# Softmax of the third phase: exponentials per head from PSUM on ScalarE, normalization on ScalarE and VectorE

**Trace summary.** How to read it: one execution, slowest core, us unless ns; L and a number is a source line. 1 busy time by engine, 2 the same in 40 slices (tenths; PEclk the granted TensorE clock), 3 DMA queues, 4 the chain that set the end, 5 groups by cost and what they waited for, 6 DMA issues and landing times. The chain is left out here.

```text
span 2265.0 us, 27104 instructions
## 1 busy us (share of the span) xinstructions
PE 2049.4 (90%) x9072; PEld 1624.4 (72%) x9072; DVE 1550.4 (68%) x2357; ACT 1008.9 (45%) x1401; POOL 294.4 (13%) x177
## 2 busy tenths in 40 slices
PE   5999999989999978999999999999579888988876
PEld 4777777777777766787787877877457666766654
DVE  7989798888989755554455454544377877776753
ACT  7667677676767744222222222322243333233321
POOL 0000000000000000001001010010123333333332
PEclk8999999999999998999999999999789999999977
DMA  3242424334342555151341422513401210112111
GB/s 150 80 162 93 168 97 173 130 118 157 126 158 97 195 184 192 48 168 65 102 149 37 149 86 82 167 48 119 147 21 33 61 55 33 33 61 60 36 34 33
DMA packets 116933, 232.63 MB, mean 103 GB/s; under 512 B 12731, under 2 KB 13499, under 8 KB 113765
## 3 DMA queue, kind: packets, MB, share of 16 engines
q1 hardware_dynamic: 102229, 197.87, 26.1%
q10 hardware_dynamic: 14608, 33.58, 3.8%
HBM read 180.75 MB, written 50.66 MB: 102 GB/s over the span
## 5 line engine op out<-in xcount | busy, mean ns | idle before, releaser
L1144 ACT ACTIVATE b_relu<-b_wide 128x512 f32<-128x512 f32 x128 | 76.5, 598 | 525.3 <-PE b_wide L83 520.9
L1228 DVE TENSOR_TENSOR b_sq<-b_relu 128x512 f32<-128x512 f32 x128 | 88.6, 692 | 249.6 <-ACT b_relu L1144 249.4
L81 PE MATMUL a_joint<-a_wt_hi 128*128 128x512 f32 x512 | 208.6, 407 | 24.6 <-issue 15.0
L81 PE MATMUL b_wide<-b_in_hi,w_hi 128*128 128x512 f32 x512 | 204.9, 400 | 20.7 <-POOL b_in_lo L1173 17.0
L82 PE MATMUL b_wide<-b_in_lo,w_hi 128*128 128x512 f32 x512 | 202.6, 396 | 0.0
L83 PE MATMUL b_wide<-b_in_hi,w_lo 128*128 128x512 f32 x512 | 202.3, 395 | 0.0
L82 PE MATMUL b_back<-b_wv_lo,b_sq_hi 128*128 128x512 f32 x512 | 202.2, 395 | 0.0
L83 PE MATMUL b_back<-b_wv_hi,b_sq_lo 128*128 128x512 f32 x512 | 202.2, 395 | 0.0
L82 PE MATMUL a_joint<-a_wt_lo,a_wt_hi 128*128 128x512 f32 x512 | 202.0, 395 | 0.0
L83 PE MATMUL a_joint<-a_wt_hi,a_wt_lo 128*128 128x512 f32 x512 | 202.0, 395 | 0.0
L81 PE MATMUL b_back<-b_wv_hi,b_sq_hi 128*128 128x512 f32 x512 | 201.9, 394 | 0.0
(11 more groups left out here) (197 smaller groups left out, 4929.3 us busy)
## 6 DMA issues: line engine op xcount, KB each, us to landing
a_wt<-w_dram SPq DMA_DIRECT2D x128, 512.0 KB, 3.2
b_w<-w_dram SPq DMA_DIRECT2D x128, 256.0 KB, 2.8
b_h<-h_scratch SPq DMA_DIRECT2D x9, 1024.0 KB, 5.5
a_x<-x_dram SPq DMA_DIRECT2D x8, 1024.0 KB, 5.3
h_scratch<-a_h ACTq DMA_DIRECT2D x8, 1024.0 KB, 4.5
x_scratch<-a_x ACTq DMA_DIRECT2D x8, 1024.0 KB, 6.2
wc_scratch<-a_k ACTq DMA_DIRECT2D x32, 256.0 KB, 2.0
rc_scratch<-a_going ACTq DMA_DIRECT2D x32, 256.0 KB, 2.0
```

The source lines that it names most:

```text
L81: nc.tensor.matmul(out, s_hi, m_hi, start=start, stop=False)
L1144: nc.scalar.activation(relu[:, o % 2], wide[o % 2][:], ACT.Relu).then_inc(relu_done.sem, 1)
L1228: nc.vector.tensor_tensor(sq[:, o % 2], relu[:, o % 2], relu[:, o % 2], ALU.mult).then_inc(sq_done.sem, 1)
```

**Timings so far.**

| | before |
|---|---|
| median of 3 runs | 2267.56 us |
| profiled execution, its own time | 2267.07 us |
| its span in the profile | 2265.0 us |
| TensorE busy over the span | 2049.4 us (90%) |
| VectorE / ScalarE / GpSimd busy over the span | 1550.4 / 1008.9 / 294.4 us |
| TensorE busy, 1860 to 2160 us | 266.4 of 300 us |
| VectorE busy, the same stretch | 221.9 us |
| ScalarE busy, the same stretch | 95.7 us |
| GpSimd busy, the same stretch | 112.1 us |

**Task.**

```python
q = _split_heads(query @ Wq.T + bq)          # 16 heads of 32 channels
k = _split_heads(key @ Wk.T + bk)            # key = value = ctx_1024, 77 tokens
v = _split_heads(value @ Wv.T + bv)
scores = jnp.einsum('bhnd,bhmd->bhnm', q, k)
attn = jax.nn.softmax(scores, axis=-1)
out = jnp.einsum('bhnm,bhmd->bhnd', attn, v)
out = out.transpose(0, 2, 1, 3).reshape(B, N, D_MODEL)
return out @ Wo.T + bo
...
x = _layernorm(x + cross_attention(x, ctx_1024, ...), axis=-1)
x = _layernorm(x + ffn(x, W1, b1, W2, b2), axis=-1)   # both layers folded into one 512x512 matrix and a bias
```

**Patch.** The steps of the softmax now run over the pairs of head groups first, then over the tokens. VectorE takes the negated maximum and keeps the reciprocal. ScalarE takes the exponential of each head by itself, straight from PSUM, with the maximum as bias and the row sum as a second output. The multiplication by the reciprocal is one instruction on VectorE for steps 0 to 3 and eight instructions on ScalarE for steps 4 to 7. VectorE also takes over `wc_lo` and the addition of the feed-forward bias; GpSimd keeps `x2 + bo` and the roots. The order on each engine is written out anew, and TensorE begins on the probabilities once the first pair is ready. Cut to its core:

```diff
-            def exponential(q, b, i):
-                t, pair = divmod(i, G // PG)
-                sc_taken.item(act, q, b, i + 1)
-                span = pr[:, b % B, t, pair * PH * KEYS:(pair + 1) * PH * KEYS]
-                nc.scalar.activation(span, span, ACT.Exp).then_inc(exp_done.sem, 1)
+            def exponential(q, b, i):
+                pair, t = divmod(i, T)
+                most_ready.item(act, q, b, i + 1)
+                for hh in range(PH):
+                    gg, head = divmod(hh, HG)
+                    at = (pair * PH + hh) * KEYS
+                    ins = nc.scalar.activation(pr[:, b % B, t, at:at + KEYS],
+                                               sc[i % 2][:, gg, head * KEYS:(head + 1) * KEYS], ACT.Exp,
+                                               bias=most[:, i % 2, gg, head:head + 1], accum_out=share[:, i, hh:hh + 1])
+                ins.then_inc(sc_taken.sem, 1)
+            def normalize(q, b, i):                 # ScalarE, steps 4 to 7
+                pair, t = divmod(i, T)
+                share_ready.item(act, q, b, i + 1)
+                for hh in range(PH):
+                    at = (pair * PH + hh) * KEYS
+                    ins = nc.scalar.mul(pr[:, b % B, t, at:at + KEYS], pr[:, b % B, t, at:at + KEYS],
+                                        share[:, i, hh:hh + 1])
+                ins.then_inc(pr_ready[pair].sem, 1)
...
# VectorE
-            softmax_front: tensor_reduce max; tensor_tensor pr = scores - most
-            softmax_back: tensor_reduce total = sum(pr); reciprocal
+            def largest(q, b, i):
+                sc_ready.item(dve, q, b, i + 1)
+                nc.vector.tensor_reduce(most[:, i % 2], heads(sc[i % 2][:, :, 0:GK]), AX_X, ALU.max, negate=True
+                                        ).then_inc(most_ready.sem, 1)
+            def shares(q, b, i):
+                sc_taken.item(dve, q, b, i + 1)
+                nc.vector.reciprocal(share[:, i], share[:, i]).then_inc(share_ready.sem, 1)
+            def normalize(q, b, i):                 # steps 0 to 3
+                nc.vector.tensor_tensor(span, span, share[:, i].unsqueeze(2).to_broadcast([P, PH, KEYS]),
+                                        ALU.mult).then_inc(pr_ready[pair].sem, 1)
+            def low_weights(q, b, m):
+                nc.vector.tensor_tensor(wc_lo[:, m], wc[:, m % 2], wc_hi[:, m].bitcast(F32), ALU.subtract
+                                        ).then_inc(wc_lo_ready.sem, 1)
+            def add_bias(q, b, t):
+                ins = nc.vector.tensor_tensor(x3[:, t], x3[:, t], bias[:], ALU.add)
...
# order on ScalarE in a period (next = the block after this one)
+ probabilities 0-4, output 0, probability 5, exp(next,0), probabilities 6-7, exp(next,1), output 1,
+ probability 8, exp(next,2), probability 9, output 2, probabilities 10-11, exp(next,3), output 3,
+ weights 0-1, exp(next,4), weights 2, normalize(next,4), weights 3, exp(next,5), high x 4,
+ exp(next,6), exp(next,7), queries x 4, high x3 x 4, normalize(next,5), (next,6), (next,7)
# GpSimd in a period
-                normalize_next(0..7), weights_low(0..3), x3 += bias, and the two below
+                add_output_bias(q, b)
+                root(q, b, 0)
+                root(q, b, 1)
```

More of the change, by code:

```diff
@@ L1406, in phase_c @@
         most_ready = sig("most_ready", STEPS)
-        exp_done = sig("exp_done", STEPS)
-        total_ready = sig("total_ready", STEPS)
         share_ready = sig("share_ready", STEPS)
-        pr_ready = sig("pr_ready", STEPS, places=2)
+        pr_ready = [sig(f"pr_ready{pair}", T) for pair in range(G // PG)]
         pt_ready = sig("pt_ready", G * KC)
@@ L1471, in _ @@
             weight(wq_raw, "xwq", s_q_raw)
-            for to, src in ((cols[:], io["cols"]), (ident[:], io["ident"])):
+            for to, src in ((cols[:], io["cols"][:, COLS.index("bq") * M:]), (ident[:], io["ident"])):
                 sp.dma_start(to, src).then_inc(s_consts.sem, 16)
@@ L1508, in _, with turned @@
         def _(pe):
[L1509 to L1515, removed]
+            def turned(source, m, ready):
+                for t in range(T):
+                    last = nc.tensor.transpose(ring[m][:, t * P:(t + 1) * P],
+                                               source[:, t, m * P:(m + 1) * P], ident[:])
+                last.then_inc(ready.sem, 1)
             def by_tokens(t, source, weight, ready, block_ready):
@@ L1526, in by_tokens, with query @@
                 last.then_inc(ready.sem, 1)
[L1528 to L1536, removed]
+            def query(q, b, g):
+                part = slice(g * P, (g + 1) * P)
+                for m in range(M):
+                    xt_taken.item(pe, q, b, max(g, m) + 1)
+                    last = split_product(nc, ring[g][:], (wq_hi[:, m, part], wq_lo[:, m, part]),
+                                         (xt_hi[:, m], xt_lo[:, m]), m == 0, m == M - 1)
+                last.then_inc(q_ready.sem, 1)
             def scores(q, b, i):
-                t, pair = divmod(i, G // PG)
+                pair, t = divmod(i, T)
                 sc_taken.place(pe, q, b, i + 1)
@@ L1551, in _ @@
             x2_in[0].item(pe, 0, 0, 1)
-            transposes(x2[:, 0], xt_ready, lambda m: None)
+            for m in range(M):
+                turned(x2[:, 0], m, xt_ready)
             pe.wait_ge(s_lo.sem, 1)
-            queries(0, 0)
+            for g in range(G):
+                query(0, 0, g)
             pe.wait_ge(s_context.sem, 16)
@@ L1571, in _ @@
             pe.wait_ge(s_keys_taken.sem, 1)
-            transposes(x2[:, 1], xt_ready, lambda m: None)
+            for m in range(M):
+                turned(x2[:, 1], m, xt_ready)
             pe.wait_ge(s_values_taken.sem, B)
@@ L1576, in _, with turn_probabilities @@
                 scores(0, 0, i)
-            queries(0, 1)
+            for g in range(G):
+                query(0, 1, g)
             pe.wait_ge(s_lo.sem, 4)
             def period(q, b, more):
+                def turn_probabilities(i):
+                    g, j = divmod(i, KC)
+                    for t in range(T):
+                        last = nc.tensor.transpose(
+                            ring[j][0:ROWS[j], t * P:(t + 1) * P],
+                            pr[:, b, t, g * GK + j * P:g * GK + j * P + ROWS[j]], ident[:])
+                    last.then_inc(pt_ready.sem, 1)
                 def attend(i):
@@ L1597, in attend @@
                         last.then_inc(pt_used.sem, 1)
[L1599 to L1627, removed]
+                pr_ready[0].item(pe, q, b, T)
+                ffn_taken.place(pe, q, b, 1)
+                turn_probabilities(0)
+                ffn_taken.place(pe, q, b, 3)
@@ new lines, in period @@
+                ffn_taken.place(pe, q, b, 2)
+                turn_probabilities(1)
+                turn_probabilities(2)
+                if more:
+                    scores(q, b + 1, 0)
+                pr_ready[0].item(pe, q, b, T)
+                pt_taken.item(pe, q, b, 1)
+                turn_probabilities(3)
+                ffn_taken.place(pe, q, b, 4)
+                attend(0)
+                pt_taken.item(pe, q, b, 2)
+                turn_probabilities(4)
+                attend(1)
@@ new lines, in period @@
+                pt_taken.item(pe, q, b, 3)
+                attend(2)
+                turn_probabilities(5)
+                pr_ready[1].item(pe, q, b, T)
+                pt_taken.item(pe, q, b, 4)
+                turn_probabilities(6)
+                if more:
+                    scores(q, b + 1, 1)
+                o_taken.item(pe, q, b, 1)
+                attend(3)
+                pt_taken.item(pe, q, b, 5)
+                turn_probabilities(7)
+                pt_taken.item(pe, q, b, 6)
@@ new lines, in period @@
+                attend(4)
+                turn_probabilities(8)
+                if more:
+                    scores(q, b + 1, 2)
+                attend(5)
+                pr_ready[1].item(pe, q, b, T)
+                pt_taken.item(pe, q, b, 7)
+                turn_probabilities(9)
+                if more:
+                    scores(q, b + 1, 3)
+                pt_taken.item(pe, q, b, 8)
+                turn_probabilities(10)
+                o_taken.item(pe, q, b, 2)
+                attend(6)
@@ new lines, in period @@
+                attend(7)
+                pt_taken.item(pe, q, b, 9)
+                attend(8)
+                turn_probabilities(11)
+                if more:
+                    scores(q, b + 1, 4)
+                o_taken.item(pe, q, b, 3)
+                attend(9)
+                attend(10)
+                attend(11)
+                pt_taken.item(pe, q, b, 10)
+                by_tokens(0, (ot_hi, ot_lo), (wo_hi, wo_lo), proj_ready, lambda g: o_taken.item(pe, q, b, g + 1))
+                pt_taken.item(pe, q, b, 11)
@@ new lines, in period @@
```

(304 more changed lines are left out.)

151 lines of the change are left out of this document (68 added, 83 removed).

**Effect.** Change in run time: -2.7%.

The changed kernel takes 2206.76 us (2203.97 to 2207.68, 4 runs) beside 2269.03 us (2267.14 to 2271.79, 4 runs) of the kernel before: ratio 0.9728, 95% interval 0.9712 to 0.9743, faster by 62.3 us.

What follows compares the result with a forecast made beforehand. The prediction took TensorE to be held up by attention evictions ending on VectorE, about 10.7 us a period; winning 4 us, 32 us in eight periods, gave 2267.6 - 32 = 2236 us, range 2205 to 2272 us.

Steps and rivals of the forecast that it cites:

- the relief of VectorE: Softmax steps: subtraction (0.80 us) and sum (0.785 us) of every step leave VectorE, 12.7 us a period, 6.3 beside the attention.
- What bounds the kernel: Third phase: TensorE, busy 266 of 300 us, waits for the attention's eviction chain, whose waits end on VectorE.
- How large the waits are: Attention evictions: 24.7 us for probabilities' low parts, 18.1 us for the output's, about 10.7 us a period, 86 in eight.
- The terms of the sum: Per period: VectorE loses 12.7 us and gains 8.6; ScalarE's load goes from some 20 to some 42 us.
- 12.7 us taken and 8.6 us given: VectorE per period: subtractions and sums leave; four multiplications, four low weights and four bias additions arrive, outside the attention.
- I take 4 us of the 10.7 us as won: TensorE's eviction waits in the attention: 4 us won a period, 32 us in eight periods.
- has to hide: Beside the attention, exponential steps hold ScalarE 2.3 us instead of 0.72, 6.4 us more; the new order must hide it.
- The way to the other side: ScalarE: exponentials of 0.45 us, steps of 3.6 us delay probability roundings; 2 us lost a period, 2284 us; slower 0.18.

Runs made afterwards that it cites:

- the swap: Kernel before, with only a head group's output read ahead of the last probability chunk on ScalarE and VectorE: 2243.12 us.

**Why the direction was right and the size half of what was measured.**

The main cause of the 62.3 us: the order in which ScalarE and VectorE read a finished head group's output, and where the softmax steps stand around that reading, now that each step holds VectorE shorter. With only the readings moved back behind the last chunk of probabilities, the changed kernel took 2243.5 us; with only that move made in the kernel before, 2243.1 instead of 2267.8 us. The rest needs order and arithmetic together. The new arithmetic alone made the old kernel slower (2299.8 us). The new order with the old arithmetic won 14 us (2253.8 us), with GpSimd's work moved as in the changed kernel and VectorE so busy for 58.8 instead of 53.9 us a period. Both together won 61 to 62 us.

The prediction of 2236 us (range 2205 to 2272 us) had the engine and the direction right, and 2206.8 us lies 2 us inside the lower end of the range. In part that was luck: the relief of VectorE, on which it rested, made the kernel 32 us slower in the old order and won only in the new one, whose own worth the prediction left out.

- **What bounds the kernel.** The prediction said that TensorE waits for evictions that end on VectorE. Right: those waits fell, and idle time of TensorE went from 8.8 to 3.7 us a period. VectorE and ScalarE are busy for 47.3 and 45.1 us of a period of 64.9 us, TensorE for 61.1 us.
- **How large the waits are.** It divided 42.8 us of waits (TensorE for the low parts of the probabilities and of the output) by four periods. The stretch of 260 us held three and a half periods of 73.8 us and three full attentions, as its 12 output evictions, four to an attention, show; 42.8 / 3 is 14.3 us, 114 us in eight periods, not 86. Four additions to a period were counted, and these fell into four periods; the waits fell into three. These waits of weight load and of matmul overlap, so even per period they add to more than TensorE's idle time of 8.8 us.
- **The terms of the sum.** Eight exponentials hold ScalarE for 2.4 us (starts 0.30 us apart, the row-sum read in between); 2.3 us were predicted. A multiplication on ScalarE takes 0.26 us when eight run in a row (2.11 us), for 0.29; on VectorE 0.78 us, for 0.80. ScalarE's load is 45.1 us a period, for 42, since it started from 23.5 and not from some 20 us. These were close. VectorE's load fell by 6.6 us a period (53.9 to 47.3), where 12.7 us taken and 8.6 us given leave 4.1; 0.9 us of the difference lies in the eight normalizations of `c_x` a period, 537 ns each where they were 651 ns; the cause, and that of the rest, is not known. The period was put at about 64 us; it was 73.8 us before, and 64.9 us is what it became.
- **GpSimd.** It was said not to be what TensorE waited for. With all of GpSimd's work put back the changed kernel took 2209.1 us, 2.3 us more: right for the changed kernel; in the old order it was not tried.
- **The step that failed: "I take 4 us of the 10.7 us as won".** It was a share without a row behind it, and it measured 8.9 us a period in the steady part (5.1 us of idle time and 3.8 us of TensorE's busy time), 8.1 us as the mean of eight. Two terms were missing. The order was named as something that "has to hide" ScalarE's longer steps, but was not read for what it does by itself: the old order made TensorE's next product wait for a chain of chunk, chunk and output on two engines (for one group VectorE read the output 2.4 us after TensorE had stopped, 1909.75 to 1912.18 us, behind two chunks and four normalizations of the second norm, 1.91 us), and the new one cuts it. The other is the clock, below, which added to the idle time won.
- **The way to the other side.** It priced the row sum at 0.45 us an exponential. A read of the accumulator does appear behind each one, 217 ns long, but it overlaps with its neighbours and a pair costs 0.30 us. The mechanism, roundings that queue behind a longer exponential step, is real: it is what made the old order with the new arithmetic 32 us slower. The new order avoids it by placing exponentials where chunk and output have been read.
- **Ahead of the periods** no change was predicted; the first transpose of probabilities comes 4.4 us later (1692.2 for 1687.8 us). TensorE waits there for the low part of the values in both kernels (5.1 us before, 6.0 us after), and ScalarE now spends 8.5 us ahead of it on multiplying four steps; which of these costs the 4.4 us was not tried.

TensorE's clock, in three windows of the kernel before, around its longest wait (us, TensorE busy, granted clock, DMA share, GB/s):

```profile
1977.00:1983.00 6.00, 4.31 (x26) 0.97 0.01 1
1983.00:1988.20 5.20, 0.24 (x1) 0.50 0.54 180
1988.20:1992.70 4.50, 4.49 (x14) 0.50 0.44 145
```

TensorE paused for 4.97 us, the clock fell to half (1.2 of 2.4 GHz), and for the next 4.5 us a matmul of 512 columns took 0.63 instead of 0.40 us. The Trainium skill ("TensorE: Matmul & The Clock Gate", "What's actually happening") states that the clock gate passes 2.4 GHz when TensorE is busy and 1.2 GHz after idling. This trace agrees. This wait so cost twice, but not every wait does. In the changed kernel the granted clock is 0.50 behind one wait of 2.24 us (1953.33 to 1956.33 us) and 1.00 behind another of 2.26 us (2018.62 to 2021.62 us). Of the 4.97 us themselves, VectorE stood idle for 1.61 us ahead of the last chunk, and no row shows what it waited for. Over three periods the granted clock is 0.94 before and 0.98 after, and the means of the value products fell from 0.535, 0.450 and 0.445 to 0.496, 0.411 and 0.406 us (12 of each a period), those of the probability transposes from 0.305 to 0.289 us (48 a period). These durations overlap with their neighbours (at full clock a matmul that takes 0.40 us is followed after 0.23 us), so they show which products ran slower, and their sum is not the 3.8 us of busy time.

What stays open: which of the other moves of the order (the exponentials on ScalarE, the scores on TensorE, the low parts around the second norm) carries how much of what the swap does not, since they were not tried one by one. The new order with the old arithmetic and GpSimd's work left on GpSimd was not tried either.

**What to carry to other kernels.**

- Where several engines each follow a fixed order, look at each wait of the bounding engine and ask which instructions stand ahead of its releaser that the releaser doesn't need. Moving one accumulator's reading ahead of one unrelated eviction won 25 us here with nothing else changed.
- Moving work from a loaded engine to an idle one pays only with an order that keeps the moved work out of the eviction chain: the same arithmetic cost 32 us in one order and won 47 us in the other.
- Before a wait is multiplied up to the whole kernel, divide it by the instructions of its own kind in the stretch, not by those of another part of the period.

**What the runs showed of the hardware.**

- An exponential of 128x77 from PSUM takes 335 ns, and its row sum appears as an instruction of its own of 217 ns; issued in turn, the pair starts every 0.30 us, so eight of them take 2.4 us where one exponential of 128x616 took 0.72 us. By the Trainium skill ("ScalarE: Activation LUTs", "Rules for kernel authors"), about 0.3 us for each ACTIVATE and 0.83 ns for each element, an instruction of 77 elements would take some 0.36 us by estimate. The trace's 335 ns is near it, and the 0.30 us between starts is what counts in a row.
- GpSimd busy for 77.6 instead of 19.8 us in three periods of the changed kernel, beside the same order of the others, cost next to nothing: 2209.1 beside 2206.8 us.
- TensorE's waits of nearly one length left different clocks: 0.50 behind 2.24 us and 1.00 behind 2.26 us, in two periods of one execution of the changed kernel.
